# Waiting for the last convolution tap before making the low halves of expert weights, in a Mamba + attention + MoE block

## The chip, the cores and the metric

One core of a Trainium2 chip runs the whole program in one launch. The metric is device time in microseconds (us), the median of several executions. A profiled execution comes from the hardware profiler on the same core.

## The reference, cut to what matters

Four layers with residuals run on x of shape (2, 2048, 256) in float32: a Mamba-2 style mixer, a mixture of experts (8 experts, the best 2 per token), an attention across the batch of each position, and the same mixture of experts again.

```python
x = x + mixer(layernorm(x))
x = x + ffn(layernorm(x))
x = x + attention(layernorm(x))
x = x + ffn(layernorm(x))
# in the mixer
xBC = silu(causal_depthwise_conv(xBC, conv_w, conv_b))   # 4 taps
# in the ffn, over N = 8 experts with D = 256, H = 512
h = einsum('md,ndh->nmh', x, Wl1) + bl1                  # Wl1: (8, 256, 1024)
y = einsum('nmh,nhd->nmd', silu(a) * b, Wl2) + bl2       # Wl2: (8, 512, 256)
```

## The kernel before, in words

Large products are done in three passes on operands that are each split in a rounded high half (fp32r) and a low half, the rest: high by high, high by low, low by high (`split_matmul`, L244 to L246). So each expert weight needs both halves. They are made once, during the mixer, and stored to `w_split` in DRAM; both expert stages load them from there into `RING`.

The mixer walks over 16 chunks of 128 positions, both batches at once. One pass over a chunk is a **round**, `mixer(c, n)` with n = c + 1, written out for each of the five engines. Each engine runs its own list in a fixed order, and semaphores tie the lists together; from c = 4 to 14 the list is a loop. In round c:

- **VectorE (DVE)** starts with taps of the convolution of chunk n (18 `SCALAR_TENSOR_TENSOR` at L1111, in four portions), and between them does the mask (L1126), the state products (L1135, L1144, L1151) and `outputs(c, b)` (L1157 adds DX, L1160 multiplies by ZS) for batch 0 and 1. The last 11 taps come after `outputs(c, 1)`; the last tap of all raises `tapped` to c + 2. Then come `rest(c, 1)` (L1166) and `sums(c)`: a chain of small operations on 2 or 4 columns (L1171 to L1200), the residual sum (L1211) and its statistics (L1215 to L1218), which raise `sum`.
- **ScalarE (ACT)** copies x out of PSUM (L1505), does the decays (L1470), and in rounds 3 to 14 rounds two half units of an expert weight (`split_high(c, h)`, L1540, 128x1024 each), once each half is loaded. After the second it goes on to `next_transposed` (L1529, L1530) and `yt(c, 0)` (L1478), which feeds DVE's `rest(c, 0)` (L1166). Its `xc(n)` (L1510) waits for `tapped`.
- **GpSimd (POOL)** does `inputs` (L1772, L1775) and `state` (L1765) of both batches, `prepare(n)` (L1755, L1758), and in rounds 3 to 14 `split_low(c, h)` for h = 0, 1: two `TENSOR_TENSOR` of 128x512 each at L1782, RAWLO = RAW - RAWHI, all three in SBUF.
- **TensorE (PE)** does the products. Near the end of a round it has `logits(c - 3)` (L1968), `y_back(c, 1)` (L1941, waits for DVE's L1160), then the projection of chunk n + 1, and `mix_out(c, 1)` (L244 to L246, waits for DVE's L1166).
- **SyncE (SP)** issues the DMAs one after another: `store_split(n, 0)`, `store_rows`, `next_raw(n, 0)`, then a wait for `sum`, `load_sum`, `store_sum`, `store_split(n, 1)`, `next_raw(n, 1)`. `next_raw` waits until both stores of its half have landed, since it loads over their source.

There are 12 units of raw weight (n = c - 3 = 0 to 11: eight of w1, four of w2) with two halves h each, so 24 halves of 512 KB.

```python
def next_raw(n, h):
    sp.wait_ge(split_stored[h], 32 * (n + 1))
    if n + 1 < UNITS:
        load_raw(n + 1, h)
```

Of the kernel before, what the change touches and what calls it, by code (L numbers as in the profile page):

```python
# [48 lines left out]
def hybrid_block(nc: bass.Bass, u, w_in, conv_w, conv_b, dt_bias, a_log, d_skip, norm_w, w_mix_out,  # L49
# [8 lines left out]
    with ctx:  # L58
# [7 lines left out]
        def rounded(name, inside, col, cols):  # L66


            return nc.alloc_sbuf_tensor_at(name, [P, cols], f32r, offset=place[inside] + 4 * col)[:, :]

        def sem(name):
            return ctx.enter_context(nc.semaphore(name))
# [71 lines left out]
        def barrier(eng):  # L144
# [65 lines left out]
        RAWLO, RAWHI = (rounded(n, "X", 2 * D + i * 2 * HALF, 2 * HALF).rearrange("p (h n) -> p h n", h=2)  # L210
                        for i, n in enumerate(("SPLIT_LO", "SPLIT_HI")))
# [134 lines left out]
        def norm_pe(pe, N, dest):  # L346
# [32 lines left out]
        M = {n: sem("mix_" + n) for n in (  # L379
            "act_in", "act_out", "cum", "a_now", "xts", "xbc", "taken", "tapped", "xc", "z", "zs", "rg", "bc",  # L380
            "decay", "masked", "y2", "st", "y1", "y2_read", "y1_read", "st_read", "y", "scaled", "ytr", "yth", "yt", "po", "po_out",
            "xtr", "xs", "ln_in", "ln_out", "xdec", "dx", "square", "ln", "sum", "xn", "xn_tr", "xn_t", "logits", "logits_out",
            "sum_stored", "rows_stored", "x_here", "w_hi", "w_lo")}
# [523 lines left out]
        def _(sp):  # L907
# [33 lines left out]
                                 w2[2 * (n - E) + h].rearrange("(k p) n -> p k n", p=P)).then_inc(raw_loaded[h], 16)  # L941

            def store_split(n, h):
                sp.wait_ge(M["w_lo"], 2 * n + h + 1)
                e, at, lo = (n, h * HALF, 2 * HALF) if n < E else (2 * (n - E) + h, 4 * HALF, HALF)
                for w, to in ((RAWHI, at), (RAWLO, at + lo)):
                    sp.dma_start(w_split[e, to // HF:(to + HALF) // HF].rearrange("j p n -> p j n"),
                                 in_parts(w[:, h].bitcast(f32))).then_inc(split_stored[h], 16)

# [7 lines left out]
            for c in range(NC + 3):  # L957
                n = c - 3
                if 0 <= n < UNITS:
                    store_split(n, 0)  # L960
                if n >= 0:
                    store_rows(n)
                if 0 <= n < UNITS:
                    next_raw(n, 0)
                if 1 <= c <= NC:
                    sp.wait_ge(M["sum"], c)
                    if c < NC:
                        load_sum(c)
                    store_sum(c - 1)
                if 0 <= n < UNITS:  # L970
                    store_split(n, 1)
                    next_raw(n, 1)
                if n == UNITS - 1:
                    sp.wait_ge(M["xbc"], 3 * 13)
                    sp.wait_ge(M["xts"], 13)
                    ring_load(sp, 0)
# [756 lines left out]
        def _(pool):  # L1733
# [18 lines left out]
            def prepare(n):  # L1752

                need(pool, M["rg"], 2 * n)
                pool.tensor_copy(ANOW.rearrange("p b h -> p (b h)"), PA[:, ds(16 * n, 16)]).then_inc(M["a_now"], 1)  # L1755
                need(pool, M["z"], 2 * n)
                for dst, src in ((XTSHI, XHI), (XTSLO, XLO)):
                    i = pool.tensor_copy(dst, src[:, ds(2 * n, 2), :].bitcast(f32).rearrange("p b (k t) -> p k b t", k=KD))  # L1758
                i.then_inc(M["xts"], 1)

            def state(c, b):
                q = 2 * c + b
                pool.wait_ge(M["y2"], q + 1)
                s3 = SST[:, b].rearrange("p (h n) -> p h n", h=H)
                pool.tensor_tensor(s3, s3, spread(PET[:, ds(q * 8, 8)], HD), ALU.mult).then_inc(M["scaled"], 1)  # L1765

            def inputs(c, b):
                q = 2 * c + b
                x3 = XS[:, b].rearrange("p (h n) -> p h n", h=H)
                pool.wait_ge(M["xs"], q + 1)  # L1770
                need(pool, M["st"], q - 1)
                pool.tensor_tensor(XDEC[:, b].rearrange("p (h n) -> p h n", h=H), x3,  # L1772
                                   spread(PWD[:, ds(q * 8, 8)], HD), ALU.mult).then_inc(M["xdec"], 1)
                need(pool, M["y"], q - 1)
                pool.tensor_tensor(DX[:, b].rearrange("p (h n) -> p h n", h=H), x3, spread(DSK, HD), ALU.mult  # L1775
                                   ).then_inc(M["dx"], 1)

            def split_low(c, h):
                pool.wait_ge(M["w_hi"], 2 * c + (h - 5))
                for i in range(2):  # L1780
                    x = slice(i * 512, (i + 1) * 512)
                    ins = pool.tensor_tensor(RAWLO[:, h, x], RAW[:, h, x], RAWHI[:, h, x].bitcast(f32), ALU.subtract)  # L1782
                ins.then_inc(M["w_lo"], 1)

            def mixer(c, n):
                if c is not None:
                    for b in range(2):
                        inputs(c, b)
                        state(c, b)
                if n is not None:  # L1790
                    prepare(n)
                if c is not None and (not isinstance(c, int) or 0 <= c - 3 < UNITS):
                    for h in range(2):
                        split_low(c, h)
            mixer(None, 0)
            for c in range(4):
                mixer(c, c + 1)
            with pool.Fori(4, NC - 1) as c:
                mixer(c, c + 1)
# [403 lines left out]
```

## Time and profile before

| | |
|---|---|
| median of 3 runs | 1855.97 us (1854.76 to 1856.77) |
| the profiled execution, own time | 1857.58 us |
| its span, first to last instruction | 1855.8 us |
| busy: PE, PEld, DVE | 1611.6 us (87%), 1365.9 (74%), 1323.7 (71%) |
| busy: ACT, POOL | 795.0 us (43%), 738.8 (40%) |
| mixer rounds with split work (c = 3 to 14) | about 185 to 521 us of the span |
| one such round | about 27.9 us |
| a round without it (c = 1, 2) | about 25 us |
| mean granted TensorE clock | 0.948 |

Busy times are sums over the instructions of an engine. The program has stages with different limits, so a share of the span doesn't tell what one stage is worth. In rows of the timeline the first number is the start in the span, the second the time that the row covers, and the bracket at the end is the idle time of the engine just before, with what ended it.

### The profile page before, as it was taken

The page shows a single profiled execution, that of the slowest core. Times are in us where ns is not written, and L with a number is a line of the kernel's source. Part 1 is how long each engine was busy: PE and PEld are TensorE (multiplying, and loading weights), DVE is VectorE, ACT ScalarE, POOL GpSimd, SP SyncE. Part 2 cuts the span into 40 slices and gives each one's busy share as a digit, 9 for nine tenths or more (in the row PEclk, how much of TensorE's full clock was granted, in tenths as well). Part 3 has the DMA queues.
Part 4 walks back from the last instruction along what each step waited for, and adds up shares of the span by engine and source line. Part 5 has one row for each costly group of instructions (what it writes and reads, how often), then busy time and mean ns, then how long its engine had stood idle before and what let it go on. Part 6 is the DMA issues. An engine that isn't in the chain of part 4 may idle for free. (4 is left out here: it accounts for less than half of the span.)

```text
span 1855.8 us, 35792 instructions
## 1 busy us (share of the span) xinstructions
PE 1611.6 (87%) x9680; PEld 1365.9 (74%) x9681; DVE 1323.7 (71%) x3042; ACT 795.0 (43%) x1648; POOL 738.8 (40%) x845
## 2 busy tenths in 40 slices
PE   3799999999873899999995799999994899989997
PEld 3778778778753677777774588888883677777776
DVE  6368888888858567667664577777768666667665
ACT  2478888888840222222231344444430222222221
POOL 2222544544510455555574222112110455555554
PEclk9999999999975899999998899999995899999999
DMA  4000333443445445453533203100002155453532
GB/s 150 29 1 23 124 133 132 154 139 130 153 142 207 132 114 119 103 129 72 139 67 61 97 24 108 39 28 23 23 29 105 36 118 114 91 137 74 127 78 41
DMA packets 119554, 173.60 MB, mean 94 GB/s; under 512 B 20912, under 2 KB 74416, under 8 KB 119120
## 3 DMA queue, kind: packets, MB, share of 16 engines
q1 hardware_dynamic: 92096, 134.76, 22.1%
q0 software_dynamic: 27408, 38.22, 12.6%
q8 instruction: 25, 0.41, 0.1%
q14 instruction: 25, 0.20, 0.0%
HBM read 111.73 MB, written 61.21 MB: 93 GB/s over the span
## 5 line engine op out<-in xcount | busy, mean ns | idle before, releaser
L765 ACT ACTIVATE HIDDEN_HI<-BK 128x512 fp32r<-128x512 f32 x142 | 85.0, 598 | 554.8 <-PE BK L732 554.8
L719 PE MATMUL BK<-RING,TOKENS_HI 128*128 x568 | 242.3, 427 | 2.3 <-SPq L557 2.3
L722 PE MATMUL BK<-RING,TOKENS_HI 128*128 x568 | 230.3, 405 | 4.0 <-issue 4.0
L725 PE MATMUL BK<-RING,TOKENS_LO 128*128 x568 | 227.7, 401 | 0.0
L244 PE MATMUL BK<-RING,HIDDEN_HI 128*128 x568 | 169.6, 299 | 3.5 <-DVE HIDDEN_LO L845 3.1
L685 POOL COPY IDC<-IDX 128x1 int32 (+1 forms) x142 | 103.2, 727 | 150.1 <-DVEq L147 130.1
L245 PE MATMUL BK<-RING,HIDDEN_HI 128*128 x568 | 161.3, 284 | 0.0
L687 POOL DMA_INDIRECT KEEP<-xn_dram,IDC x142 | 144.7, 1019 | 41.0 <-POOL IDC L685 41.0
L246 PE MATMUL BK<-RING,HIDDEN_LO 128*128 x568 | 159.3, 280 | 0.0
L1111 DVE SCALAR_TENSOR_TENSOR PHASE<-PHASE 128x256 f32<-128x256 f32 x288 | 124.7, 495 | 28.7 <-ACT PHASE L1459 28.7
L1822 POOL TENSOR_TENSOR KEEP<-KEEP,PHASE 128x512 f32<-128x512 f32 x32 | 40.0, 1251 | 246.3 <-PE BK L2059 245.0
L244 PEld LDWEIGHTS BK<-RING,HIDDEN_HI 128*128 128x128 f32 x568 | 108.7, 191 | 38.6 <-issue 36.4
L722 PEld LDWEIGHTS BK<-RING,TOKENS_HI 128*128 128x128 f32 x568 | 108.6, 191 | 27.6 <-issue 12.4
L698 POOL DMA_INDIRECT out<-KEEP,IDC x71 | 114.0, 1605 | 36.7 <-POOL IDC L696 32.9
L698 POOL DMA_INDIRECT acc_dram<-KEEP,IDC x71 | 113.4, 1597 | 32.5 <-POOL IDC L696 30.5
L725 PEld LDWEIGHTS BK<-RING,TOKENS_LO 128*128 128x128 f32 x568 | 108.6, 191 | 21.1
L719 PEld LDWEIGHTS BK<-RING,TOKENS_HI 128*128 128x128 f32 x568 | 108.3, 191 | 20.2 <-issue 2.5
L696 POOL COPY IDC<-IDX 128x1 int32 (+1 forms) x142 | 26.0, 183 | 242.9 <-DVE KEEP L801 203.1
L1772 POOL TENSOR_TENSOR PHASE<-PHASE 128x512 f32<-128x512 f32 x32 | 34.1, 1067 | 221.1 <-ACT PHASE L1505 221.1
L788 DVE TENSOR_TENSOR KEEP<-BK,X 128x512 f32<-128x512 f32 x142 | 97.4, 686 | 32.4 <-PE BK L725 31.8
L777 DVE COPY GATE<-KEEP 128x1 f32 x142 | 21.8, 154 | 133.0 <-PE BK L725 133.0
L793 DVE SCALAR_TENSOR_TENSOR KEEP<-KEEP,GATE 128x512 f32<-128x512 f32 x142 | 106.7, 752 | 12.9
(306 smaller groups left out, 4827.3 us busy)
## 6 DMA issues: line engine op xcount, KB each, us to landing
RING<-w_split SPq DMA_DIRECT2D x96, 512.0 KB, 4.3
X<-in_w SPq DMA_DIRECT2D x24, 512.0 KB, 3.6
w_split<-SPLIT_HI SPq DMA_DIRECT2D x24, 512.0 KB, 3.5
w_split<-SPLIT_LO SPq DMA_DIRECT2D x24, 512.0 KB, 4.3
X<-in_b SPq DMA_DIRECT2D x2, 4096.0 KB, 15.7
X<-in_u SPq DMA_DIRECT2D x2, 2048.0 KB, 12.4
X<-in_u SPq DMA_DIRECT2D x16, 256.0 KB, 2.9
acc_dram<-KEEP SPq DMA_DIRECT2D x16, 256.0 KB, 3.2
```

The source lines that it names most:

```text
L244: pe.matmul(out, hi, w_hi, start=start, stop=False)
L245: pe.matmul(out, hi, w_lo, start=False, stop=False)
L246: return pe.matmul(out, lo, w_hi, start=False, stop=stop)
L685: st(eng.tensor_copy(IDC[:, p:p + 1], IDX[:, ds(t, 1)]))
L687: eng.indirect_dma_start(out=XG[:, p, :], out_offset=None, in_=xn_dram, in_offset=bass.IndirectOffsetOnAxis(ap=IDC[:, p:p + 1], axis=0)).t ...
L698: eng.indirect_dma_start(out=acc, out_offset=bass.IndirectOffsetOnAxis(ap=IDC[:, 2 + p:3 + p], axis=0), in_=YO[:, p, :], in_offset=None, c ...
L719: eng.matmul(out, XFH[:, p, x], hi, start=k == 0, stop=False)
L722: eng.matmul(out, XFH[:, p, x], lo, start=False, stop=False)
L725: i = eng.matmul(out, XFL[:, p, x], hi, start=False, stop=k == KD - 1)
L788: eng.tensor_tensor(HB[:, p], BK[2 * p + 1][:, :], B1[:, ds(e, 1), HF:2 * HF], ALU.add).then_inc(r["hb"], 1)
L793: eng.scalar_tensor_tensor(HB[:, p], HB[:, p], GATE[:, p:p + 1], HA[:, p], ALU.mult, ALU.mult).then_inc(r["gated"], 1)
L1111: ins = dve.scalar_tensor_tensor(ACC[:, m], XB[:, m, :, s:s + P], CW[:, m, s:s + 1], ACC[:, m], ALU.mult, ALU.add)
```

## The change

Two things are changed, both in the work on expert weights inside the mixer. POOL waits for DVE's last tap of the round (`tapped` reaches c + 2) before its four `TENSOR_TENSOR` of `split_low`. And SP no longer waits for the low half before it stores the high half: the high half's store waits for `w_hi` (ACT's rounding), the low half's for `w_lo` (POOL's subtraction).

```diff
             def store_split(n, h):
-                sp.wait_ge(M["w_lo"], 2 * n + h + 1)
                 e, at, lo = (n, h * HALF, 2 * HALF) if n < E else (2 * (n - E) + h, 4 * HALF, HALF)
-                for w, to in ((RAWHI, at), (RAWLO, at + lo)):
+                for w, to, done in ((RAWHI, at, M["w_hi"]), (RAWLO, at + lo, M["w_lo"])):
+                    sp.wait_ge(done, 2 * n + h + 1)
                     sp.dma_start(w_split[e, to // HF:(to + HALF) // HF].rearrange("j p n -> p j n"),
                                  in_parts(w[:, h].bitcast(f32))).then_inc(split_stored[h], 16)
...
                 if n is not None:
                     prepare(n)
                 if c is not None and (not isinstance(c, int) or 0 <= c - 3 < UNITS):
+                    pool.wait_ge(M["tapped"], c + 2)
                     for h in range(2):
                         split_low(c, h)
```

No instruction changes its place in an engine's list; the waits do. On SP, one round of the mixer reads before (`mix_...` are the semaphores, X is where the raw weights lie):

```order
L947 DMA w_split<-SPLIT_HI 128x2x512 [waits mix_w_lo]
L947 DMA w_split<-SPLIT_LO 128x2x512
L933 DMA xn_dram<-W 128x2x256 [waits mix_xn]
L938 DMA X<-in_w 128x1024 [waits split_stored0]
L924 DMA X<-in_u 128x2x256 [waits mix_sum]
L928 DMA acc_dram<-KEEP 128x2x256
L947 DMA w_split<-SPLIT_HI 128x2x512 [waits mix_w_lo]
L947 DMA w_split<-SPLIT_LO 128x2x512
L938 DMA X<-in_w 128x1024 [waits split_stored1]
```

and in the changed kernel:

```order
L947 DMA w_split<-SPLIT_HI 128x2x512 [waits mix_w_hi]
L947 DMA w_split<-SPLIT_LO 128x2x512 [waits mix_w_lo]
L933 DMA xn_dram<-W 128x2x256 [waits mix_xn]
L938 DMA X<-in_w 128x1024 [waits split_stored0]
L924 DMA X<-in_u 128x2x256 [waits mix_sum]
L928 DMA acc_dram<-KEEP 128x2x256
L947 DMA w_split<-SPLIT_HI 128x2x512 [waits mix_w_hi]
L947 DMA w_split<-SPLIT_LO 128x2x512 [waits mix_w_lo]
L938 DMA X<-in_w 128x1024 [waits split_stored1]
```

The order of the nine DMAs stayed; the wait for the low half moved from the first store of a pair to the second. On POOL, in the loop over the rounds, at `split_low`, the change reads:

```order
-L1779 REGISTER_ALU
+L1793 REGISTER_ALU
+L1779 REGISTER_ALU [waits mix_tapped]
 L1782 TENSOR_TENSOR SPLIT_LO<-X,SPLIT_HI 128x512 [waits mix_w_hi]
 L1782 TENSOR_TENSOR SPLIT_LO<-X,SPLIT_HI 128x512
```

The subtractions stayed behind `prepare` and ahead of the next round's `inputs`, with the wait for `tapped` ahead of them.

## Rows read from the trace of the kernel before

**Rows 1.** Timeline of POOL, round 10 and the start of the next
```profile
380.16 1.04 POOL L1772 TENSOR_TENSOR PHASE<-PHASE 128x512 f32<-128x512 f32 x1 [12.72 <-ACT PHASE L1505]
...
389.85 5.43 POOL L1782 TENSOR_TENSOR SPLIT_LO<-X,SPLIT_HI 128x512 fp32r<-128x512 f32 x4
408.00 1.04 POOL L1772 TENSOR_TENSOR PHASE<-PHASE 128x512 f32<-128x512 f32 x1 [12.73 <-ACT PHASE L1505]
```

**Rows 2.** Timeline of DVE, the same round
```profile
378.60 1.67 DVE L1111 SCALAR_TENSOR_TENSOR PHASE<-PHASE 128x256 f32<-128x256 f32 x4 [0.60 <-ACT PHASE L1459]
...
391.74 0.69 DVE L1166 TENSOR_TENSOR MIX_YT_LO<-BK,MIX_YT_HI 128x512 fp32r<-128x512 f32 x1 [0.55 <-ACT MIX_YT_HI L1478]
392.35 1.79 DVE L1157 TENSOR_TENSOR PHASE<-PHASE 128x512 f32<-128x512 f32 x1
394.25 1.58 DVE L1160 TENSOR_TENSOR PHASE<-PHASE 128x512 f32<-128x512 f32 x1
395.75 4.44 DVE L1111 SCALAR_TENSOR_TENSOR PHASE<-PHASE 128x256 f32<-128x256 f32 x11
400.11 0.68 DVE L1166 TENSOR_TENSOR MIX_YT_LO<-BK,MIX_YT_HI 128x512 fp32r<-128x512 f32 x1
...
401.37 0.17 DVE L1176 TENSOR_TENSOR STATS<-STATS 128x4 f32<-128x4 f32 x1
...
402.17 0.17 DVE L1178 SCALAR_TENSOR_TENSOR STATS<-STATS 128x4 f32<-128x4 f32 x1
...
405.70 0.15 DVE L1218 BATCH_NORM_AGGREGATE STATS<-STATS 128x2 f32<-128x6 f32 x1
```

**Rows 3.** Timeline of DVE, the same two operations in round 2, without split work
```profile
171.66 0.68 DVE L1157 TENSOR_TENSOR PHASE<-PHASE 128x512 f32<-128x512 f32 x1
172.44 0.69 DVE L1160 TENSOR_TENSOR PHASE<-PHASE 128x512 f32<-128x512 f32 x1
```

**Rows 4.** Timeline of PE, round 10
```profile
389.79 0.66 PE L1960 MATMUL BK<-CST,W 128*128 128x128 f32 x4 [0.52 <-ACT W L1521]
...
394.95 0.37 PE L1968 MATMUL BK<-WR,STATS 128*128 128x8 f32 x2
395.97 0.63 PE L1941 MATMUL BK<-CST,PHASE 128*128 128x128 f32 x4 [0.66 <-DVE PHASE L1160]
```

**Rows 5.** Timeline of ACT, round 10
```profile
389.64 1.04 ACT L1540 ACTIVATE SPLIT_HI<-X 128x1024 fp32r<-128x1024 f32 x1
...
397.62 1.28 ACT L1510 ACT_TABLE_LOAD   x1
400.22 1.49 ACT L1510 ACTIVATE PHASE<-PHASE 128x1536 f32<-128x1536 f32 x1 [1.31 <-DVE PHASE L1111]
```

**Rows 6.** Attention stage, a subtraction of DVE with both sources in SBUF: alone
```profile
1044.38 0.42 DVE L1322 TENSOR_TENSOR KEEP<-KEEP 128x256 f32<-128x256 f32 x1
```

**Rows 7.** The same subtraction later, with an operation of POOL that it meets
```profile
1111.04 1.27 DVE L1322 TENSOR_TENSOR KEEP<-KEEP 128x256 f32<-128x256 f32 x1
```

**Rows 8.** Timeline of POOL, the operation that it meets
```profile
1110.56 1.46 POOL L1822 TENSOR_TENSOR KEEP<-KEEP,PHASE 128x512 f32<-128x512 f32 x1 [10.31 <-PE BK L2059]
```

**Rows 9.** Timeline of SP, end of round 10 and start of round 11
```profile
405.88 0.37 SPq L924 DMA_DIRECT2D X<-in_u  x1
...
407.32 0.56 SPq L947 DMA_DIRECT2D w_split<-SPLIT_LO  x1
412.07 0.37 SPq L940 DMA_DIRECT2D X<-in_w  x1
```

**Rows 10.** The page's DMA issues: count, KB each, median us from issue to landing
```profile
X<-in_w SPq DMA_DIRECT2D x24, 512.0 KB, 3.6
```

**Rows 11.** Timeline of PE, end of round 14, mix_out(14, 1)
```profile
512.25 0.58 PE L244 MATMUL BK<-MIX_OUT_HI,MIX_YT_HI 128*128 128x256 f32 x1 [4.24 <-DVE MIX_YT_LO L1166]
```

**Rows 12.** Windows: length, PE, PEld, DVE, ACT, POOL busy, PEclk, DMA share, GB/s
```profile
512.00:514.00 2.00, 1.75 (x8) 1.75 (x9) 1.69 (x12) 1.12 (x1) 0.00 (x0) 0.50 0.00 0
...
516.00:518.00 2.00, 2.00 (x13) 1.91 (x12) 1.20 (x5) 0.00 (x0) 0.00 (x0) 0.64 0.00 0
```

## The prediction, before the change was run

> **What bounds the kernel now.** I read the busy shares first, then the timeline of each engine in the mixer, since the change touches nothing else. No engine is full there, so the rounds must hang on a loop of waits, and a saving counts only where it lies on every loop that is nearly as long.
>
> A round takes 408.00 - 380.16 = 27.84 us [rows 1]. Call T the moment at which `tapped` is raised; DVE's next row starts at 400.11 [rows 2]. The loop that closes now: ACT waits 1.31 us for the taps and starts `xc` at 400.22 [rows 5]; after it ACT feeds the next chunk to DVE, which had waited 0.60 us for it in front of its taps at 378.60 [rows 2]. From there DVE runs to T. So T sets the round.
>
> What makes T late is a collision. POOL's four subtractions run from 389.85 to 395.28 [rows 1]. DVE's L1157 and L1160 of `outputs(c, 1)` fall into them and take 1.79 and 1.58 us [rows 2]; in a round without split work the same two take 0.68 and 0.69 us [rows 3]. From start to start, 392.35 to 394.25 is 1.90 us, against 0.78 us there. The collision costs (1.79 - 0.68) + (1.58 - 0.69) = 2.00 us of each round. L1166 at 391.74 runs beside POOL too and keeps its 0.69 us [rows 2]: one of its sources is in PSUM, while L1157 and L1160 have both in SBUF.
>
> The next loop goes through PE. PE waits 0.66 us for L1160 before `y_back(c, 1)` [rows 4]; its other long wait, 0.52 us for ACT at 389.79 [rows 4], lies on a chain of PE and ACT that the change does not touch. Once L1160 is early, PE follows its own work and that chain: 27.84 - 0.66 = 27.18 us for a round. ACT would be ready as well: its table is loaded at 397.62 + 1.28 = 398.90 [rows 5].
>
> **The change part by part.**
>
> *The collision with `outputs` goes.* T comes 2.00 us earlier in the frame of the round, and by the PE loop a round can give 0.66 us of it.
>
> *The wait for the last tap.* Behind it on POOL are the four subtractions, then the next round's `inputs`, for which POOL idles 12.73 us now [rows 1]; starting at T + 0.3, say (an estimate from DVE's 0.60 and 0.66 us waits, which hold more than a hand-over), POOL is done near T + 5.6, so `inputs` cost nothing. But the subtractions now lie beside `rest(c, 1)` and `sums(c)`. These last from 400.11 to 405.85, T to T + 5.74 [rows 2]. From 401.37, T + 1.26, on they contain small operations with both sources in SBUF, 0.20 us apart (five, L1176 to L1178, from 401.37 to 402.17) [rows 2].
>
> What one costs under POOL the trace shows only for larger ones. L1322 takes 0.42 us alone [rows 6] and 1.27 us where it starts 0.48 us behind a POOL operation of 1.46 us [rows 7, 8]: it ends at 1112.31, POOL at 1112.02, so it stood still until nearly the end of POOL's. If a small one is held in the same way, each of four takes up one subtraction, and the chain gets past the fourth only when POOL is done: T + 5.6 instead of T + 1.26 + 4 x 0.20 = T + 2.06, a delay d of 3.5 us. From below d is 0 (they slip between POOL's accesses); from above 4.5 us, if the single-source ones ahead of them, from about T + 0.6, are held too. I take 3.5, by [rows 6 to 8], the nearest.
>
> The Trainium skill has the same as a rule (SBUF — State Buffer, Who interferes with whom): a DVE instruction with two SBUF inputs contends with a GpSimd one that reads SBUF, and whoever is second "fully blocks" until the first is done. The trace agrees for a large operand [rows 7]; that the lock holds an operation of four columns no row shows. By the rule the sum is the one with d = 3.5, without it the one with d near 0.
>
> *Who waits for `sums`.* DVE's next taps: with d = 3.5 they start at T + 9.3, in the frame 400.11 - 2.00 + 9.3 = 407.4 against 406.4 now, about where PE's `within` begins to notice, so a tenth or two at most. And SP: its wait for `sum` is followed by `load_sum`, `store_sum`, the stores of half 1 and the load of the next raw half 1, and that load feeds ACT. This closes a second loop:
>
> - T to the end of `sums`: 5.74 + d, then 0.03 to `load_sum` at 405.88 [rows 2, 9]
> - `load_sum` to the issue of the raw load, when the stores have landed: 412.07 - 405.88 = 6.19 [rows 9]
> - landing of the raw load: 3.6 [rows 10]
> - ACT's rounding of half 1 and what follows, to DVE's L1166: 391.74 - 389.64 = 2.10 [rows 2, 5]
> - L1166 to T: 400.11 - 391.74 = 8.37, less the 2.00 = 6.37 [rows 2]
>
> The sum is 24.0 + d. Today ACT reaches this load 389.64 + 27.84 = 417.48, while it has landed at 412.07 + 3.6 = 415.7: 1.8 us of slack. With d = 3.5 this loop takes 27.5 us, longer than the PE loop and 0.32 us shorter than a round now.
>
> *The early store of the high half.* For half 0 it leaves at about 387 instead of with the low half and takes one transfer out of the crowd. For half 1 nothing comes early, because SP still stands at the low half 0 and at `sum`. The low half 0 is ready near T + 3, its store lands and the raw load of half 0 goes out before T + 9, where ACT needs it only near T + 15. I cost this at nothing; its cover is SP's long wait for `sum`.
>
> *The last split round.* In round 14 PE has no projection left before `mix_out(14, 1)` and waits 4.24 us for DVE's L1166, which hangs on T [rows 11]. Here the whole 2.00 us count. Behind this wait TensorE is at its lower level of 1.2 GHz: the granted clock is 0.50 at 512 to 514, and still 0.64 at 516 to 518 [rows 12]. Half speed over about 5 us cost 2.5 us. The wait shrinks to some 3 us; whether the clock then holds I can't tell, so 0 to 2.5 us more; I take 0.
>
> *Sum.* Eleven rounds (3 to 13) at 0.32 us, 3.5 us, and 2.0 us in round 14: 5.5 us. The profiled execution took 1857.58 us (span 1855.8 and 1.8 around it) and would take 1852.1; the median stands 1.6 us below it, so 1855.97 - 5.5 = **1850.5 us**.
>
> **The rivals.** About 0.2% (3.7 us) is what a measurement of this kernel can tell from no change.
>
> *A: small operations are not held.* Then d is at most about 1 (L1211 alone), the loop through SP takes 25 us and PE's 27.18 us counts: 11 x 0.66 + 2.0 = 9.3 us, 1846.7 us, and 1844.2 if the clock in round 14 holds too. For it: no row shows a small one held. Against: L1322 was held [rows 7].
>
> *B: the loop through SP takes back the eleven rounds,* d between about 3.7 and 4.0: gain 0 to 3 us, 1853 to 1856 us. For it: d is an estimate from spans of POOL, which are rough, and the 3.6 us of the raw load grow if the load of half 0 falls into the same crowd.
>
> *C, slower: the single-source operations are held too.* POOL's first subtraction then stops DVE at T + 0.6, d is 4.5 and the loop through SP takes 28.5 us, 0.7 us more than a round now: 11 x 0.7 - 2.0 = 5.7 us, 1861.7 us. It decides from d = 3.84, where the loop equals 27.84, and makes the whole slower from d = 4.0. Against: L1166 with its one SBUF source is not held at all [rows 2]. The same page of the Trainium skill (SBUF — State Buffer) says that a `tensor_scalar` of DVE in a two-port mode takes the shared pair too; no row shows one under POOL.
>
> *D: the waits do nothing,* because something else holds T. Against it: the same two operations are faster without POOL's work beside them [rows 3].
>
> **How the numbers follow.** Forecast (gain 3.7 to 8 us) 0.37, A 0.27, B with D 0.23, C 0.13. Faster by over 0.2%: 0.37 + 0.27 = 0.64; within 0.2%: 0.23; slower by over 0.2%: 0.13. The range reaches from A with a held clock, 1843.5, over B to 1857.5; C above it and a little below are left out.
>
> **What would show it.** L1157 and L1160 at 0.68 and 0.69 us in rounds 3 to 14 (first step). L1782 starting within 0.5 us behind the last tap (second). The small operations L1176 to L1181 at 1 us and more instead of 0.17, four of them a round, and `sums` ending near T + 9.2 (the third; rival A: still 0.17 us). ACT idle before the second L1540, waiting for a DMA, in nearly every round; a round of 27.5 us. If the round is 27.2 with PE waiting for ACT alone, A holds; if it is over 27.84, C. It would be wrong at the root if the round shrank while L1157 stayed long, or if the time came from another stage.

## The result

| | before | changed |
|---|---|---|
| median of 4 runs each | 1855.37 us (1854.62 to 1856.77) | 1921.49 us (1920.03 to 1923.31) |
| ratio, 95% interval | | 1.0357 (1.0343 to 1.037): slower |
| span of the profiled execution | 1855.8 us | 1918.2 us |
| mean granted TensorE clock | 0.948 | 0.925 |

The change costs 66 us where 5.5 us of gain were forecast. From one start of `sums` (L1188) to the next, round by round:

| rounds | before | changed |
|---|---|---|
| 2 to 3 | 27.63 us | 25.68 us |
| 3 to 4 | 27.87 | 32.47 |
| 4 to 5 | 27.92 | 33.76 |
| 8 to 9 and most others | 27.84 | 34.11 |
| 14 to 15 | 25.14 | 25.10 |

The first split round is 1.95 us shorter, as the first step of the prediction has it. Each of the next eleven is longer, by 4.6 us at first and soon by 6.3, together 66.6 us. So the loss is in the rounds with split work, all of it, and it comes one round late: something that the wait does at the end of a round is paid in the next. From here on line numbers behind L1792 are one higher, so PE's `within`, L1929 of before, is L1930.

The timeline of DVE in a round of the changed kernel, to be laid beside [rows 2]:

```profile
399.60 0.68 DVE L1157 TENSOR_TENSOR PHASE<-PHASE 128x512 f32<-128x512 f32 x1
400.39 0.69 DVE L1160 TENSOR_TENSOR PHASE<-PHASE 128x512 f32<-128x512 f32 x1
401.00 4.44 DVE L1111 SCALAR_TENSOR_TENSOR PHASE<-PHASE 128x256 f32<-128x256 f32 x11
405.35 0.68 DVE L1166 TENSOR_TENSOR MIX_YT_LO<-BK,MIX_YT_HI 128x512 fp32r<-128x512 f32 x1
405.95 0.96 DVE L1188 TENSOR_SCALAR STATS<-PHASE 128x2 f32 x1
406.83 0.16 DVE L1191 TENSOR_SCALAR STATS<-STATS 128x2 f32<-128x2 f32 x1
407.02 1.15 DVE L1171 TENSOR_SCALAR STATS<-STATS 128x4 int32<-128x4 int32 x1
408.20 1.20 DVE L1173 TENSOR_SCALAR STATS<-STATS 128x4 int32<-128x4 int32 x1
409.44 1.19 DVE L1176 TENSOR_TENSOR STATS<-STATS 128x4 f32<-128x4 f32 x1
410.66 0.16 DVE L1178 SCALAR_TENSOR_TENSOR STATS<-STATS 128x4 f32<-128x4 f32 x1
...
414.78 0.15 DVE L1218 BATCH_NORM_AGGREGATE STATS<-STATS 128x2 f32<-128x6 f32 x1
415.50 4.59 DVE L1111 SCALAR_TENSOR_TENSOR PHASE<-PHASE 128x256 f32<-128x256 f32 x4 [0.57 <-DVE STATS L1217]
420.02 1.21 DVE L1126 TENSOR_TENSOR W<-W,BK 128x1024 f32<-128x1024 f32 x1
```

And POOL's, beside [rows 1]:

```profile
405.60 5.00 POOL L1782 TENSOR_TENSOR SPLIT_LO<-X,SPLIT_HI 128x512 fp32r<-128x512 f32 x4 [8.38 <-DVE PHASE L1111]
414.23 1.04 POOL L1772 TENSOR_TENSOR PHASE<-PHASE 128x512 f32<-128x512 f32 x1 [3.63 <-ACT PHASE L1505]
415.23 1.04 POOL L1775 TENSOR_TENSOR PHASE<-PHASE 128x512 f32<-128x512 f32 x1
416.23 1.22 POOL L1765 TENSOR_TENSOR PHASE<-PHASE 128x512 f32<-128x512 f32 x1
417.42 1.22 POOL L1772 TENSOR_TENSOR PHASE<-PHASE 128x512 f32<-128x512 f32 x1
418.60 1.22 POOL L1775 TENSOR_TENSOR PHASE<-PHASE 128x512 f32<-128x512 f32 x1
```

Read them as one story, from T, the last tap, at 405.35. The four subtractions start 0.25 us behind it. Four of DVE's small operations stand still for about 1 us each, one under each subtraction; L1191 and those behind the last subtraction keep their 0.16 us. `sums` end at 414.93, T + 9.58 instead of T + 5.74 before: d is 3.84 us. The next taps start at T + 10.15. And now they lie behind the start of POOL's `inputs` (414.23), where before they had started 1.55 us ahead of them, at 406.45 against 408.00 [rows 1]. The rows of DVE and PE before:

```profile
406.45 1.67 DVE L1111 SCALAR_TENSOR_TENSOR PHASE<-PHASE 128x256 f32<-128x256 f32 x4 [0.60 <-ACT PHASE L1459]
408.04 1.21 DVE L1126 TENSOR_TENSOR W<-W,BK 128x1024 f32<-128x1024 f32 x1
...
410.13 1.89 PE L1929 MATMUL BK<-PHASE,W 128*128 128x64 f32 x16
```

From 414.23 to 419.82 five operations of POOL run end to end with their operands in SBUF, and the four taps, whose operands are there too, take 4.59 us instead of 1.67. So the mask L1126 comes d + 2.92 = 6.8 us later behind T than before, less the 2 us by which T is early.

PE, same round; its `within(c, 0)` (L1930), 16 products of batch 0 with the masked matrix, needs the mask:

```profile
415.42 1.10 PE L1922 MATMUL BK<-PHASE 128*128 128x512 f32 x2 [0.35 <-POOL PHASE L1772]
421.33 3.65 PE L1930 MATMUL BK<-PHASE,W 128*128 128x64 f32 x16 [4.82 <-issue]
...
429.56 1.90 PE L1930 MATMUL BK<-PHASE,W 128*128 128x64 f32 x16
```

```profile
415.00:417.00 2.00, 1.17 (x3) 0.30 (x2) 1.50 (x2) 1.87 (x3) 2.00 (x3) 1.00 0.27 68
417.00:419.00 2.00, 0.00 (x0) 0.00 (x0) 2.00 (x3) 1.99 (x9) 2.00 (x3) 0.75 1.07 395
...
421.00:427.00 6.00, 5.67 (x21) 5.23 (x22) 3.81 (x8) 1.21 (x1) 0.00 (x0) 0.50 0.55 175
427.00:429.00 2.00, 2.00 (x5) 1.04 (x4) 1.90 (x3) 1.32 (x3) 0.00 (x0) 0.69 0.00 0
429.00:431.00 2.00, 2.00 (x16) 1.63 (x14) 1.41 (x3) 1.20 (x2) 1.95 (x4) 1.00 0.00 0
```

The windows have the columns of [rows 12]. PE stands still for 4.82 us ("issue" names no releaser, but the start at 421.33 is 0.10 us behind the mask's end, 420.02 + 1.21). While it stands, the granted clock falls from 1.00 to 0.50, which is 1.2 GHz, and stays there until about 428: the same 16 matmuls take 3.65 us behind the wait and 1.90 us one batch later. The group of L1930 over the split rounds (count, busy us, mean ns of one, idle before us):

```profile
L1930 PE MATMUL BK<-PHASE,W 128*128 128x64 f32 x400 | 66.7, 338 | 51.9 <-issue 51.9
```

51.9 us in eleven rounds, 4.7 each. What the slower clock costs comes on top.

### The profile page after: what moved, and what is told of

The parts are those of the page before. It is cut to its first block and busy times, and to the rows that moved or that the text cites. A ratio compares the mean times of both kernels' runs of the same rounds, so it can differ in the third digit from the quotient of the medians.

```text
span 1918.2 us, 35804 instructions
## 1 busy us (share of the span) xinstructions
PE 1638.5 (85%) x9680; PEld 1391.3 (73%) x9681; DVE 1368.4 (71%) x3042; ACT 795.2 (41%) x1648; POOL 727.8 (38%) x845
## 5 line engine op out<-in xcount | busy, mean ns | idle before, releaser
L1111 DVE SCALAR_TENSOR_TENSOR PHASE<-PHASE 128x256 f32<-128x256 f32 x288 | 153.4, 598 | 27.4 <-ACT PHASE L1459 21.4
L1930 PEld LDWEIGHTS BK<-PHASE,W 128*128 128x128 f32 x512 | 78.8, 239 | 71.9 <-issue 71.2
L1930 PE MATMUL BK<-PHASE,W 128*128 128x64 f32 x512 | 80.2, 324 | 51.9 <-issue 51.9
```

The lines of the kernel that those rows point to most:

```text
L1111: ins = dve.scalar_tensor_tensor(ACC[:, m], XB[:, m, :, s:s + P], CW[:, m, s:s + 1], ACC[:, m], ALU.mult, ALU.add)
L1930: i = pe.matmul(BK[1][:, h * HD:(h + 1) * HD], LM[:, b, h, :], XS[:, b, h * HD:(h + 1) * HD], start=True, stop=True)
```

## The experiments

Two theories. **H (late start):** POOL's subtractions hold DVE's small operations, the next taps start behind POOL's `inputs` and are held as well, the mask is late, PE waits, and its clock falls. **S (stores):** the early store of the high half and the moved stores of the low halves crowd the queues, so raw loads land late and ACT or SP holds the round. Ratios are to the kernel before, run beside each, with their 95% intervals.

| what ran | median, us | ratio | round |
|---|---|---|---|
| 1 early store alone | 1854.26 | 0.9999 (0.9987 to 1.0011) | 27.84 |
| 2 wait alone | 1920.43 | 1.0361 (1.0343 to 1.0378) | 34.12 |
| 3 half 1 alone behind T | 1876.99 | 1.0115 (1.0073 to 1.0158) | 30.73 |
| 4 changed, PE kept busy | 1887.0 | 1.0183 (1.0163 to 1.0202) | 31.07 |
| 5 before, no low halves | 1839.3 | 0.9915 (0.9891 to 0.9939) | 26.74 |
| 6 changed, no low halves | 1838.61 | 0.9915 (0.9888 to 0.9942) | 26.75 |
| 7 changed, mask ahead of taps | 1904.25 | 1.0259 (1.0233 to 1.0285) | 29 to 33 |
| 8 experiment 3, mask ahead | 1901.98 | 1.0255 (1.0228 to 1.0282) | 30.06, 31.29 in turn |
| 9 experiment 3, PE kept busy | 1863.18 | 1.0054 (1.0037 to 1.0072) | 29.11 |
| 10 last subtraction alone behind T | 1846.88 | 0.9964 (0.9949 to 0.9979) | 27.39 |
| 11 before, pieces of 256 columns | 1854.82 | 1.0002 (0.9991 to 1.0013) | 27.78 |
| 12 before, pieces of 128 columns | 1853.7 | 1.0002 (0.9991 to 1.0012) | 27.87 |

**Which half of the change (1, 2).** 1 has the new `store_split` and no wait on POOL; 2 has the wait and the old `store_split`:

```diff
-                    pool.wait_ge(M["tapped"], c + 2)
```

> The early store of the high half alone, POOL without the wait for tapped. Theory H (POOL's late subtractions hold DVE's small operations, the next taps then meet POOL's inputs, the mask comes late and PE's clock falls): nothing of that happens, the round stays at 27.8 us and the time at 1855 to 1857 us. Rival S (the stores, in another order of waits, crowd the queue or delay the raw loads): a good part of the 66 us is here, above 1900 us.

> The wait for tapped alone, the stores as before. Theory H: the whole loss, 1918 to 1924 us, rounds of 34 us. Rival S: near 1856 us.

The store costs 0.11% at most and the wait carries the whole loss. S falls. The trace of the changed kernel says the same: the second raw load leaves at 421.18, and ACT rounds it at 429.16 without waiting for a DMA:

```profile
421.18 0.35 SPq L938 DMA_DIRECT2D X<-in_w  x1
...
429.16 1.04 ACT L1540 ACTIVATE SPLIT_HI<-X 128x1024 fp32r<-128x1024 f32 x1
```

**Is it the wait, or what stands behind it (5, 6).** The subtractions cut to 8 columns, before and changed, so that the low halves are not made; the raw weights are stored in their place.

```diff
-                    x = slice(i * 512, (i + 1) * 512)
-                    ins = pool.tensor_tensor(RAWLO[:, h, x], ...
+                    x = slice(i * 512, i * 512 + 8)
+                    ins = pool.tensor_tensor(RAW[:, h, x], ...
```

> The kernel before with POOL's subtractions cut from 512 to 8 columns (the low halves are not made: that work is left out, all stores and semaphores stay). By the sum of the prediction: L1157 and L1160 fall to 0.7 us, the round to the loop through PE, 27.2 us, the time to 1844 to 1848 us. If nothing is to be had from the collision: 1855 us.

> The changed kernel with the same cut to 8 columns, so with the wait for tapped but nearly no work behind it. Theory H (all the loss comes from what the subtractions hold): the same as the run above within 3 us. If the wait for tapped or its place in POOL's list costs by itself: well above it, towards 1921 us.

The two are alike, so the wait costs nothing by itself; the loss is in where the four 512-column subtractions lie. The gain without them is larger than I expected, some 17 us against some 10: a round falls from 27.84 to 26.74, 1.10 us, where I had let PE's loop give 0.66. From which waits the other 0.44 us come was not traced.

**How much of it is the clock (4).** Five matmuls on constants (ten in the trace), into a bank that is free then, in front of PE's wait for the mask in rounds 4 to 14 of the changed kernel:

```diff
+                if b == 0 and ...:
+                    pe.wait_ge(M["zs"], q + 1)
+                    for _ in range(5):
+                        pe.matmul(BK[7][:, :], ident, CST[:, 0:512], start=True, stop=True)
                 pe.wait_ge(M["masked"], q + 1)
```

> The changed kernel with five more products of 128x128 by 128x512 on PE ahead of the wait for the mask in rounds 4 to 14; they write a PSUM bank that the next projection overwrites. Theory H with the clock as its last link: TensorE stays at 2.4 GHz, within, z and from_state run at full speed, a round takes 31 us instead of 34.1, the time 1885 to 1892 us. If the clock has no part (the round is set by DVE's chain alone): 1918 to 1924 us, or a little more.

The timeline of DVE and of PE there (more lines of code stand ahead, so the taps are L1112 and `within` is L1935), and a window:

```profile
400.21 4.44 DVE L1112 SCALAR_TENSOR_TENSOR PHASE<-PHASE 128x256 f32<-128x256 f32 x4 [0.56 <-DVE STATS L1218]
...
400.90 4.45 PE L1931 MATMUL BK<-CST 128*128 128x512 f32 x10
...
405.83 2.00 PE L1935 MATMUL BK<-PHASE,W 128*128 128x64 f32 x16 [0.48 <-DVE W L1127]
```

```profile
400.00:420.00 20.00, 19.49 (x116) 14.76 (x117) 19.08 (x29) 14.85 (x35) 7.58 (x8) 1.00 0.38 131
```

The taps are as late and as long as in the changed kernel, and PE still starts `within` when the mask is there. Only the clock differs: 1.00 throughout, 2.00 us for `within` in place of 3.65. The round is 31.07 instead of 34.12 us. So 3.05 us a round, 34 us of the 66, are the clock's. What is left is DVE's own: in one round of this kernel it idles three times, for 0.25, 0.56 and 0.50 us, so the time that POOL holds its operations lengthens the round directly.

**A dose between none and all (3, 10, 9).** In 3 the first half keeps its place and only the second stands behind the wait; in 10 only the last of the four subtractions does. Both with the early store.

```diff
-                    pool.wait_ge(M["tapped"], c + 2)
-                    for h in range(2):
-                        split_low(c, h)
+                    split_low(c, 0)
+                    pool.wait_ge(M["tapped"], c + 2)
+                    split_low(c, 1)
```

> The change, but only the subtractions of half 1 wait for tapped; those of half 0 run where they ran before. Theory H: the first two subtractions end near where L1157 starts, so L1157 and L1160 take 0.7 us; two subtractions behind tapped hold sums by 1.5 to 2 us instead of 3.8, the next taps start before POOL's inputs and take 1.7 us, PE doesn't wait long and keeps its clock: rounds of 27.2 us, 1845 to 1848 us. If it is the wait itself that costs, or any subtraction beside sums (no threshold), the time stays above 1885 us.

A miss: 22 us slower, not faster. The timeline shows the same chain with smaller numbers:

```profile
389.95 3.30 DVE L1111 SCALAR_TENSOR_TENSOR PHASE<-PHASE 128x256 f32<-128x256 f32 x4 [0.57 <-DVE STATS L1217]
390.75 1.04 POOL L1772 TENSOR_TENSOR PHASE<-PHASE 128x512 f32<-128x512 f32 x1 [6.10 <-ACT PHASE L1505]
...
393.18 1.21 DVE L1126 TENSOR_TENSOR W<-W,BK 128x1024 f32<-128x1024 f32 x1
...
394.48 3.60 PE L1930 MATMUL BK<-PHASE,W 128*128 128x64 f32 x16 [1.45 <-issue]
```

Two small operations are held, d is 1.79 us, and the taps lead the `inputs` by 0.80 us only, so most of them are held: 3.30 us. PE waits 1.45 us, and already that is followed by `within` at half speed, 3.60 us. I had taken d for the whole cost again.

> The version with half 0 as before and half 1 behind the last tap (1876.99 us, rounds of 30.7 us), with two matmuls of 512 columns more on TensorE in each round, while it waits for the mask of the next stage. If that version loses only by TensorE's clock, which falls once the first waits of 1.5 to 2 us have come, the rounds stay at 27 to 28.5 us at a granted clock of 1.00, and the time is 1848 to 1862 us. If it loses by VectorE's later taps themselves, the rounds stay at 30 us and the time at 1872 to 1882 us; the clock then is not what the rounds hang on.

With two such matmuls (four in the trace, 1.88 us together) in that wait the clock stays at 1.00 and the round is 29.11 us. That lies between the two cases I had set: 1.6 us of the 2.9 lost in a round were the clock's; 1.3 us are what the held operations cost beyond the collision at L1157 and L1160, which is gone here.

> Three of POOL's four subtractions where they were, only the fourth behind the last tap, high halves stored at once. The theory of the late start (VectorE's next taps lose when they start after POOL's inputs do) says: one held stretch of about 1.3 us at most, the taps start as far ahead of the inputs as before or more, TensorE waits for no mask, and the time is 1849 to 1857 us. The rival, that any subtraction beside the sums costs rounds of 30 us, says 1870 us or more.

```profile
369.85 1.30 POOL L1784 TENSOR_TENSOR SPLIT_LO<-X,SPLIT_HI 128x512 fp32r<-128x512 f32 x1 [4.99 <-DVE PHASE L1111]
...
370.29 0.88 DVE L1188 TENSOR_SCALAR STATS<-PHASE 128x2 f32 x1
...
376.73 2.46 DVE L1111 SCALAR_TENSOR_TENSOR PHASE<-PHASE 128x256 f32<-128x256 f32 x4 [0.57 <-DVE STATS L1217]
377.60 1.31 POOL L1772 TENSOR_TENSOR PHASE<-PHASE 128x512 f32<-128x512 f32 x1 [6.45 <-ACT PHASE L1505]
...
380.42 0.85 PE L1931 MATMUL BK<-PHASE,W 128*128 128x64 f32 x6 [0.27 <-issue]
```

One small operation is held, d is 0.73 us, the taps take 2.46 us, and PE waits 0.27 us at a clock of 1.00. The round is 27.39 us. Three subtractions still meet `outputs(c, 1)`, but L1157 takes 1.18 us instead of 1.79. This version is faster than both kernels, by 5.7 us against the one before, and faster than the 1849 us that I had expected at best. By the number of subtractions behind T, none, one, two and four, the rounds are 27.84, 27.39, 30.73 and 34.11 us (with PE kept busy 29.11 and 31.07 for the last two).

**Another order on DVE (7, 8).** The mask of batch 0 and its state product in front of the four taps, in the changed kernel and in that of experiment 3:

```diff
+                if c is not None:
+                    mask(c, 0)
+                    from_state(c, 0)
                 if n is not None:
                     dve.wait_ge(M["taken"], 3 * n + 3)
                 some_taps(0, 4)
                 if c is not None:
-                    mask(c, 0)
-                    from_state(c, 0)
                     increment(c, 0)
```

> The changed kernel, but DVE does the mask and from_state of batch 0 ahead of the round's first four taps. Theory H: the mask no longer stands behind the taps that POOL's inputs hold, so PE waits for it at most a few tenths and keeps 2.4 GHz; sums are still held by 3.8 us and taps by 2 to 3 us, which leaves DVE's own chain at about 30 us a round: 1875 to 1890 us. If the late mask is not the link between the taps and PE: 1915 us and more.

> Both: half 0 subtracted where it was before, half 1 behind tapped, and the mask ahead of the first taps. Theory H: sums held by 1.8 us, PE never waits long, the clock stays: 27.2 to 28 us a round, 1846 to 1858 us. If it comes out like the run with the half wait alone (1877 us), the order of mask and taps doesn't matter there.

Both missed what I expected. In 7 `within(c, 0)` waits only 0.39 us, so the mask was indeed what it had waited for. But the wait moves to batch 1:

```profile
388.02 1.97 PE L1931 MATMUL BK<-PHASE,W 128*128 128x64 f32 x16 [0.39 <-issue]
...
388.44 3.21 DVE L1111 SCALAR_TENSOR_TENSOR PHASE<-PHASE 128x256 f32<-128x256 f32 x4
...
395.45 2.53 PE L1931 MATMUL BK<-PHASE,W 128*128 128x64 f32 x16 [1.95 <-issue]
```

The taps now lie beside the `inputs` whatever else happens, 3.2 to 4.2 us in rounds 4 to 14 of 7 and 4.1 to 4.7 in those of 8, and delay `mask(c, 1)`. 7 gains 17 us on the changed kernel, 8 loses 25 us on experiment 3, where the mask had been less late to begin with; there L1157 and L1160 meet the subtractions of half 0 again (1.77 and 1.57 us).

The order has a price of its own, and it shows where nothing is subtracted: from the `sums` of round 1 to those of round 2 it is 31.54 us in 7 and 31.15 in 8, against 25.00 in the changed kernel. The taps of the kernel before in round 2 (first row), and the same round of 8:

```profile
158.67 1.68 DVE L1111 SCALAR_TENSOR_TENSOR PHASE<-PHASE 128x256 f32<-128x256 f32 x4 [1.33 <-ACT PHASE L1459]
...
167.18 4.69 DVE L1111 SCALAR_TENSOR_TENSOR PHASE<-PHASE 128x256 f32<-128x256 f32 x4
...
176.80 3.64 PE L1931 MATMUL BK<-PHASE,W 128*128 128x64 f32 x16 [3.15 <-issue]
```

Here `sums` are not held and no subtraction is near, and still the taps take 4.69 us once they stand beside the `inputs` (POOL's run from 165.99 to 171.59), PE waits 3.15 us for the mask of batch 1 and `within` runs at half speed. So these rounds show the second half of the chain without the first. They also mean that the long rounds of 7 say little of the subtractions: from round 3 on they average 31.1 us, no more than the one without.

**How long a hold lasts (11, 12).** The kernel before, each subtraction cut into two or four, nothing moved.

```diff
-                for i in range(2):
-                    x = slice(i * 512, (i + 1) * 512)
+                for i in range(8):
+                    x = slice(i * 128, (i + 1) * 128)
```

> The kernel before with each subtraction of 512 columns cut into two of 256, nothing moved. If a VectorE operation with both inputs in SBUF is held until the POOL instruction that runs has ended, the two outputs products (1.79 and 1.58 us now, 0.68 alone) take 0.7 to 1.4 us, and up to 0.4 us a round comes back, 1850 to 1856 us. If the hold is a share of the port whatever the instructions' length, the products stay at 1.6 to 1.8 us and the time at 1855 to 1860 us, by POOL's additional instructions.

> The kernel before with each subtraction cut into four of 128 columns (16 a round). By the hold until the running instruction has ended the products take 0.7 to 1.1 us and the time is 1845 to 1854 us; without any subtraction it was 1839.3 us, which is the floor. By a hold that goes by share the products stay at 1.6 to 1.8 us, and POOL's twelve additional instructions a round make the subtractions end later: 1856 to 1865 us.

```profile
390.09 8.89 POOL L1782 TENSOR_TENSOR SPLIT_LO<-X,SPLIT_HI 128x128 fp32r<-128x128 f32 x16
...
392.61 0.98 DVE L1157 TENSOR_TENSOR PHASE<-PHASE 128x512 f32<-128x512 f32 x1
393.69 0.77 DVE L1160 TENSOR_TENSOR PHASE<-PHASE 128x512 f32<-128x512 f32 x1
394.38 6.08 DVE L1111 SCALAR_TENSOR_TENSOR PHASE<-PHASE 128x256 f32<-128x256 f32 x11
```

The two products get shorter with POOL's pieces (1.79 and 1.58 us, then 0.84 and 1.04, then 0.98 and 0.77). That fits a hold until the instruction that runs on POOL has ended, and not one that goes by share. But POOL takes 8.89 us for the same columns instead of 5.43, so its work now lies beside the eleven taps too, which take 6.08 us instead of 4.44. From L1157's start to the last tap's end it is 7.8 us in both. The gain of a few us that I had hoped for did not come: short pieces hold each operation for less, and more operations.

## Why the prediction was wrong

1. *The collision with `outputs` goes, T 2.00 us early.* Right: L1157 and L1160 take 0.68 and 0.69 us, and the first split round is 1.95 us shorter. What a round could gain was undersized: without the subtractions it is 1.10 us (experiment 5), not 0.66.
2. *Small operations are held, d = 3.5 us.* Right in kind and near in size: 3.84. The place was off by a little. The first to be held are the single-source ones, L1188 with 2 columns at T + 0.6, as rival C had it; only one of the four is a two-source one.
3. *DVE's next taps start at T + 9.3, "about where PE's `within` begins to notice, so a tenth or two at most", and "`inputs` cost nothing".* **This is the step that failed.** The start was taken from the end of `sums`, without the 0.57 us between them and the taps: T + 10.15. Far more, I costed the taps at their old 1.67 us. They have both sources in SBUF like L1157, so they have the same price beside POOL, and the `inputs` at 408.00 [rows 1] stood only 1.55 us behind their start. The delay that I had just worked out moves them beside that work, +2.92 us. PE had 0.9 us of slack for the mask (in the kernel before it ends at 409.25, and `within` starts at 410.13). The sum of 3.84 + 2.92 - 1.95 us passes that slack by 3.9 us; PE's own wait is 4.82, as its earlier work had moved forward too.
4. *TensorE's clock.* I weighed it in round 14 alone [rows 12]. It belongs to each of the eleven rounds in which the change makes PE wait 3.8 to 4.8 us: 3.05 us each (experiment 4).
5. *The loop through SP, 24.0 + d, binds.* Wrong as the limit: SP's raw load leaves 8 us ahead of the ACT operation that needs it, because the round had grown for another reason. Rival C got the sign and the held operations right and the mechanism wrong; it gave 1861.7 us. Rival A falls on the rows of L1188 to L1176, and D on L1157 and L1160. B had d right, 3.7 to 4.0, but its loop does not bind here.
6. *The early store costs nothing.* Right (experiment 1).
7. *Round 14.* PE's wait for L1166 shrank from 4.24 [rows 11] to 2.95 us, "some 3 us" as said; the clock fell all the same, 0.50 at 576 to 580 in the span.

The parts of the loss, in a steady round: 26.74 us with no collision of the subtractions; 31.07 with all four behind T and the clock held up, so 4.33 us for the operations that are held, in `sums` and in the taps; 34.11 with the clock, 3.05 more. The kernel before pays 1.10 us of collision instead: 34.11 - 27.84 = 6.27 us, and eleven rounds of about that less the 1.95 us of round 3 are the 64.6 us by which `sums` of the last round start later. Shown by experiments: that the wait and not the store costs (1, 2), that it costs by the subtractions behind it (5, 6), that the clock is about half of it (4, 9), and that the loss grows with the number behind T (10, 3). That the taps are held by the `inputs`, and not by anything else in those microseconds, is read from the rows of six kernels: 1.67 us where they start 1.55 us ahead of them (before), 2.46 at 0.87 (experiment 10), 3.30 at 0.80 (3), 4.03 at 0.13 (9), and 4.44 and 4.59 where they start behind (4 and the changed kernel). No run was made for it alone, but rounds 1 and 2 of experiments 7 and 8 come to it: with no subtraction and `sums` on time, the taps take 4.31 and 4.69 us where the order puts them beside the `inputs`, against 1.68.

The rule of step 2 held: the Trainium skill (SBUF — State Buffer, Who interferes with whom) has a DVE instruction with two SBUF inputs contend with a GpSimd one that reads SBUF. The trace agrees, down to 4 columns (L1176, 1.19 us). By that same rule the taps beside `inputs` had a price too, and I applied it to one of the two places only.

## What to carry to other kernels

When a step is moved away from a collision, list everything that the engine does from there until its next wait, and what the other engine does at that time, and lay both lists against each other shifted by the delay just worked out. A delay of d costs d only if nothing behind it changes its neighbours; here 3.84 us became 6.8, because the next block slid from ahead of POOL's work to beside it. The same holds for a new order on one engine: the mask ahead of the taps cost over 6 us even in rounds without split work. Then look at what PE's slack is at its first wait behind that: a tuned pipeline that keeps TensorE at 2.4 GHz pays twice for a wait, here 3.05 us for the clock beside 4.33 for the operations that are held. And dose a move: a quarter of this one gained 0.36% where all of it lost 3.6%.

## What the runs showed of the hardware

- A `TENSOR_SCALAR` of DVE on 2 or 4 columns, one source in SBUF, is held by a POOL `TENSOR_TENSOR` like a large one: 0.96 us (L1188), 1.15 (L1171) and 1.20 (L1173) instead of 0.15 to 0.17. L1166, a `TENSOR_TENSOR` with its other source in PSUM, keeps 0.68 to 0.69 beside POOL. I had taken that row as evidence against rival C; it says nothing of a `TENSOR_SCALAR`. The rule named there (the Trainium skill, SBUF — State Buffer, Who interferes with whom: a `tensor_scalar` in a two-port mode can take the port pair that DVE shares with GpSimd) fits these rows, down to 2 columns; in which mode the three ran, no row shows.
- Of DVE's small operations one stands still for each POOL instruction; before the next hold one passes (L1191, 0.16 us) or none. POOL is held in turn: its L1765, L1772 and L1775 take 1.22 us beside the taps, 1.04 alone. How much of the 8.89 us of the sixteen small subtractions is holding, and how much their number, was not separated; the shortest one took 0.45 us.
- A wait of PE of 1.45 us (experiment 3) was followed by 16 matmuls in 3.60 us instead of 1.89. One of 0.27 us (experiment 10), and one of 0.87 us behind matmuls on constants (experiment 9), was not. The length of the wait does not settle it: in experiment 8 a wait of 2.28 us left the granted clock at 1.00, and one of 1.95 us in the next round was followed by 0.50. That alternation goes with its rounds of 30.06 and 31.29 us.

```profile
272.56 1.97 PE L1931 MATMUL BK<-PHASE,W 128*128 128x64 f32 x16 [2.28 <-issue]
...
302.29 3.65 PE L1931 MATMUL BK<-PHASE,W 128*128 128x64 f32 x16 [1.95 <-issue]
```
